# Gating before the gather, a centred qkv weight, roots by Ln and Exp, and one distance table in the head of an audio tower kernel

### Which function is being tuned?

```python
# x: (32, 375, 64); selected: 187 tokens of each sequence
scores = einsum('bnf,fo->bn', x, score_proj)
_, top_idx = top_k(scores, 187)                       # in order of score
h = take(x, top_idx) * sigmoid(take(scores, top_idx))[:, :, None]

a = layernorm(h)                                      # no scale, no shift
q, k, v = split(a @ qkv_w.T + qkv_b)                  # 8 heads of 8
q, k = q / max(norm(q), 1e-12), k / max(norm(k), 1e-12)
attn = q @ k.T * exp(min(logit_scale, log 100))
rel = sign(i - j) * log1p(abs(i - j))                 # first coordinate is 0
bias = relu(rel @ mlp1_w.T + mlp1_b) @ mlp2_w.T + mlp2_b     # (head, i, j)
h = h + softmax(attn + bias) @ v @ proj_w.T + proj_b

n = layernorm(layernorm(h)) * gamma + beta
# 8 experts (64 -> 128 -> 64, exact gelu), the two best by n @ Wr + br, softmax weights
return h + sum over e of w[e] * (gelu(n @ W1[e] + b1[e]) @ W2[e] + b2[e])
```

### What was edited?

Everything up to the first attention products is rebuilt.

- Tokens are loaded first, in whole rows of 192 values; scores are in a tile of their own, and VectorE weighs sequences 0 and 1 itself. The sigmoid is taken for all tokens before the gather, GpSimd gates them, and the gated tokens are split into a high and a low f16 part.
- `features` makes the transposed selection of both parts (128 partitions) in one f16 product per column, and `gather` the untransposed one for the moments.
- The qkv weight is multiplied with 64 (I - 1/64) twice stacked, so that the product with raw tokens is already centred; 1/sqrt and the bias are put on afterwards by VectorE (`affine`).
- Reciprocal roots in the head, and the first in the tail, are exp(-0.5 ln v) on ScalarE with one Newton round on VectorE.
- The distance table is made once, and its reversed copy is an eviction that reads backwards. The store and the fetches are issued before the experts' weights.
- Weights are turned on the host, and five on-chip transposes go.
- The sums, rankings and placings of sequences 2 and 3 stand later in VectorE's order.

```diff
-            sp.dma_start(flip16[:, :, :], shifts).then_inc(flip_loaded, 16)
-            sp.dma_start(wscore[:, :], ...)
-            for b in range(B):
-                sp.dma_start(X[:, b, :, 0:C], x_v[b, :, :, :]).then_inc(x_loaded[b], 16)
...
+            sp.dma_start(X[0:FIRST, 0, :, :], x_v[0, 0:FIRST, :, :]).then_inc(x_loaded[0], 16)
+            sp.dma_start(X[FIRST:TP, 0, :, :], x_v[0, FIRST:TP, :, :]).then_inc(x_loaded[0], 16)
+            for b in range(1, B):
+                sp.dma_start(X[:, b, :, :], x_v[b, :, :, :]).then_inc(x_loaded[b], 16)
...
+            sp.wait_ge(dist_rev, 1)
+            sp.dma_start(dist_rows[:, 2, :], dist16[:, 2, :]).then_inc(rev_stored, 16)
+            sp.wait_ge(dist_lo, 1)
+            sp.dma_start(dist_rows[:, 0:2, :], dist16[:, 0:2, :]).then_inc(dist_stored, 16)
+            sp.wait_ge(rev_stored, 16)
+            sp.dma_start(bias_q[:, :, :], shifted(2, 1, 1, ROWS, WQ)).then_inc(q_loaded, 16)
...
+            def token_root(b):                                    # ScalarE
+                t = slice(2 * b, 2 * b + 2)
+                act.wait_ge(ln_var, b + 1)
+                nc.scalar.activation(ln_l[:, t], ln_v[:, t], ACT.Ln).then_inc(ln_root, 1)
+                act.wait_ge(ln_root, 2 * b + 1)
+                nc.scalar.activation(ln_y[:, t], ln_l[:, t], ACT.Exp, scale=-0.5).then_inc(ln_root, 1)
...
+            nc.scalar.activation(dist16[:, 2, 1:1 + REL], reversed_dist, ACT.Identity,
+                                 bias=m2bs[:, :], scale=KSCALE).then_inc(dist_rev, 1)
...
+            def moments(b):                                       # VectorE
+                dve.wait_ge(gathered, b + 1)
...
+                for i in range(2):
+                    nc.vector.bn_stats(stats[:, 2 * b + i, :], hs_at[b][:, i * C:(i + 1) * C]).then_inc(hs_steps, 1)
+                nc.vector.tensor_copy(hsel[:, b, :, :].rearrange("p t f -> p (t f)"), hs_at[b]).then_inc(hs_out, 1)
...
+            def affine(b):
+                dve.wait_ge(ln_steps, NEWTON * (b + 1))
+                dve.wait_ge(qkv_ready, b + 1)
+                for half in range(2):
+                    nc.vector.scalar_tensor_tensor(qkv[:, b, half, :], qkv_at[b][0:HALF, half * 3 * C:(half + 1) * 3 * C],
+                                                   ln_y[:, 2 * b + half:2 * b + half + 1], qkv_bias[:, :], ALU.mult,
+                                                   ALU.add).then_inc(qkv_out, 1)
...
             # VectorE's order, after the first rankings
+            scale_heads(1)
+            for n in range(8):
+                split_max(0, n)
+
+            for c in range(TC):
+                rank_column(2, c)
+            for c in range(TC):
+                place_column(2, c)
+            for hh in range(4):
+                transposed_keys(1, hh)
+            gate_of(3)
             for c in range(TC):
                 rank_column(3, c)
             for c in range(TC):
                 place_column(3, c)
...
+            def features(b):                                      # TensorE
+                pe.wait_ge(onehot_done, TC * (b + 1))
+                pe.wait_ge(hi_done, b + 1)
+                pe.wait_ge(lo_done, b + 1)
...
+                for c in range(TC):
+                    last = mm(turned_at[b], Xg16[:, b, c, :], onehot[:, b, c, :], start=c == 0, stop=c == TC - 1)
+                last.then_inc(turned, 1)
...
+            scores_row(1)
+            pe.wait_ge(ident_ready, 1)
+            keep_awake(12)
+            features(0)
+            gather(0)
+            keep_awake(8)
+            queries_keys_values(0)
+            keep_awake(8)
+            features(1)
+            gather(1)
+            keep_awake(8)
+            queries_keys_values(1)
+            scores_row(2)
+            keep_awake(8)
+            transpose_heads(0)
+            keep_awake(12)
...
+            logits(0, 0)
+            logits(0, 1)
             transpose_heads(1)
+            logits(0, 2)
+            features(2)
+            gather(2)
+            logits(0, 3)
+            scores_row(3)
+            logits(0, 4)
+            logits(0, 5)
+            row_max(1, 0)
+            queries_keys_values(2)
...
+    centre = np.tile(XSCALE * (np.eye(C) - 1.0 / C), (1, 2)).astype(np.float32)
```

More of the change, by code:

```diff
@@ L32 @@
 QW = 32
[L33 removed]
+FIRST = 120
+LENBIG = 2.0 ** 40
+EXP_LN = "natural_log_exp_and_others"
+ON_DVE = 2
 CHUNKS = ((0, 2), (2, 1), (3, 1))
@@ L39, with root @@
 POOL_TILES = 6
-NORMED = 1 + RSQRT
-LENGTHS = 3 + RSQRT
+NEWTON = 3
+XSCALE = 64.0
 GATES = 16
 MAXTILES = 2 * max(count for _, count in CHUNKS)
[L46 to L53, removed]
+def root(c):
+    return RSQRT if c else NEWTON
 def chunk_tiles(c):
@@ L66, in normed @@
 def normed(c):
-    return sum(4 * tiles(k) + 3 + RSQRT for k in range(c))
+    return sum(4 * tiles(k) + 3 + root(k) for k in range(c))
 def passed(eng, sem, value):
@@ new lines, in gate_exps, with high_tokens, turned_tokens @@
+            def gate_exps(b):
+                act.wait_ge(score, b + 1)
+                nc.scalar.activation(egate[:, b, :], score_of[:, b, :], ACT.Exp, scale=-1.0).then_inc(gate_exp, 1)
+            def high_tokens(b):
+                act.wait_ge(gated, b + 1)
+                nc.scalar.activation(Xg16[:, b, :, 0:C], Xg[:, b, :, :], ACT.Copy).then_inc(hi_done, 1)
+            def turned_tokens(b):
+                act.wait_ge(turned, b + 1)
+                if b >= ON_DVE:
+                    act.wait_ge(gathered, b + 1)
+                nc.scalar.activation(hT16[:, b, :], turned_at[b], ACT.Copy).then_inc(turned_out, 1)
@@ new lines, in token_root, with squares @@
+            def token_root(b):
[4 more added lines that the diff above has]
+                nc.scalar.activation(ln_y[:, t], ln_l[:, t], ACT.Exp, scale=-0.5).then_inc(ln_root, 1)
+            def squares(b):
+                act.wait_ge(qkv_out, 2 * (b + 1))
+                nc.scalar.activation(sq[:, b, :, :], qkv[:, b, :, 0:2 * C], ACT.Square).then_inc(squared, 1)
@@ L529, in _ @@
+            nc.scalar.activation(qk_scale[:, 0, :], ls[:, :], ACT.Exp).then_inc(scale_ready, 1)
+            squares(0)
+            turned_tokens(1)
+            length_root(0)
+            token_root(1)
             high_parts(0)
             repeated_parts(0)
-            normed_tokens(1)
-            queries_keys_values(1)
+            squares(1)
+            gate_exps(2)
+            gate_exps(3)
             transposed(0)
-            gathered_tokens(2)
+            length_root(1)
+            high_tokens(2)
@@ L538, in _ @@
             queries_less_max(0)
-            for u in range(3):
-                exps(0, u)
-            high_parts(1)
+            exps(0, 0)
+            exps(0, 1)
+            transposed(1)
+            exps(0, 2)
+            turned_tokens(2)
             exps(0, 3)
-            repeated_parts(1)
+            high_tokens(3)
             exps(0, 4)
-            transposed(1)
+            token_root(2)
             exps(0, 5)
-            normed_tokens(2)
             exps(0, 6)
-            queries_keys_values(2)
+            squares(2)
             exps(0, 7)
-            queries_keys_values(3)
+            turned_tokens(3)
             queries_less_max(1)
+            length_root(2)
+            token_root(3)
+            squares(3)
             exps(1, 0)
@@ new lines, in _, with weigh_tokens @@
+            for b in range(B):
+                nc.vector.memset(stack[:, b, :, 0, :, 3 * D:QW], 0.0)
+                nc.vector.memset(stack[:, b, :, 1, :, 3 * D:QW], 1.0)
+            nc.vector.memset(onT[C:C + 1, :], 1.0).then_inc(const_dve, 1)
+            h_tiles = hsel[:, :, :, :].rearrange("p b t f -> p (b t) f")
+            def weigh_tokens(b):
+                dve.wait_ge(x_loaded[b], 32 if b == 0 else 16)
+                nc.vector.tensor_tensor(prod[:, b, :, :], X[:, b, :, :],
+                                        wscore[:, :].rearrange("p (o f) -> p o f", o=1).broadcast_to([TP, TC, C]),
+                                        ALU.mult).then_inc(weighed, 1)
@@ new lines, in sum_score, with gate_of @@
+            def sum_score(b):
+                if b < ON_DVE:
+                    dve.wait_ge(weighed, b + 1)
+                else:
+                    dve.wait_ge(products, b + 1 - ON_DVE)
+                nc.vector.tensor_reduce(score_of[:, b, :].rearrange("p (c o) -> p c o", o=1), prod[:, b, :, :], AX.X,
+                                        ALU.add).then_inc(score, 1)
+            def gate_of(b):
+                dve.wait_ge(gate_exp, b + 1)
+                nc.vector.tensor_scalar(egate[:, b, :], egate[:, b, :], 1.0, None, ALU.add).then_inc(gate_one, 1)
+                dve.wait_ge(gate_one, b + 1)
+                nc.vector.reciprocal(gate[:, b, :], egate[:, b, :]).then_inc(gate_done, 1)
@@ L772, in norm_step @@
                                             ALU.add).then_inc(norm_steps, 1)
+                elif root(c) == NEWTON:
+                    if k == 1:
```

(88 more changed lines are left out.)

544 lines of the change are left out of this document (264 added, 280 removed).

### What does the profiler show before the change?

One profiled execution on the slowest core, in us unless ns is written; L12 is line 12 of the kernel. 1 busy time (PEld: TensorE's weight loads), 2 busy tenths in 40 slices (PEclk: granted clock), 3 DMA queues, 4 the chain that ended last, 5 costly groups with the idle time before them and its releaser, 6 DMA issues. The chain is left out here.

```text
span 117.7 us, 2465 instructions; the slowest of 8 cores (113.1 to 117.7 us)
## 1 busy us (share of the span) xinstructions
PE 100.0 (85%) x843; PEld 71.5 (61%) x843; DVE 90.6 (77%) x371; ACT 50.2 (43%) x133; POOL 30.6 (26%) x63
## 2 busy tenths in 40 slices
PE   2806999999685897979889988999899999999950
PEld 2803463899572275757248644875587587888840
DVE  4605958996979989355984788578979889999993
ACT  4100232303167303764238813553577965727330
POOL 7945173000040000300003590000000004757730
PEclk9995555559999755599999999999999999999995
DMA  1223170002893000000000000000000000000000
GB/s 23 25 46 86 20 170 0 3 12 56 151 143 51 0 6 0 6 0 0 0 6 0 0 0 0 0 6 0 0 0 8 0 0 6 8 8 11 18 12 16
DMA packets 8220, 2.63 MB, mean 22 GB/s; under 512 B 5531, under 2 KB 8196, under 8 KB 8208
## 3 DMA queue, kind: packets, MB, share of 16 engines
q1 hardware_dynamic: 7098, 2.47, 11.5%
q10 hardware_dynamic: 1110, 0.01, 0.5%
HBM read 2.27 MB, written 0.21 MB: 21 GB/s over the span
## 5 line engine op out<-in xcount | busy, mean ns | idle before, releaser
L737 DVE TENSOR_REDUCE stack<-s 94x2 f16<-94x374 f32 x32 | 17.1, 546 | 4.1 <-PE s L1110 3.8
L446 ACT ACTIVATE P<-s 94x376 f32<-94x376 f32 (+1 forms) x32 | 15.2, 478 | 8.2 <-PE s L1138 8.0
L1135 PE MATMUL s<-bias_k,flip 96*94 96x376 f16 (+1 forms) x64 | 17.5, 358 | 1.0 <-ACT qT L439 0.7
L372 POOL TENSOR_TENSOR yw<-yw 94x256 f32<-94x256 f32 (+2 forms) x18 | 9.1, 504 | 30.9 <-DVE yw L848 29.9
L1108 PE MATMUL s<-bias_q,flip 96*94 96x374 f16 x32 | 11.8, 368 | 3.5 <-DVE stack L737 2.0
L346 POOL TENSOR_TENSOR stack<-qn,stack 94x128 f16<-94x128 f32 x8 | 3.2, 424 | 44.1 <-ACT stack L421 44.1
L1236 PE MATMUL s<-ident 128*128 128x128 f16 (+1 forms) x114 | 11.9, 276 | 2.3 <-POOL ident L315 2.3
L1236 PEld LDWEIGHTS s<-ident 128*128 128x128 f16 (+1 forms) x114 | 10.9, 143 | 2.6 <-POOL ident L315 2.3
L493 ACT ACTIVATE hT<-s,b1c 128x188 f32<-128x188 f32 x32 | 11.2, 419 | 3.1 <-PE s L1202 2.9
L1138 PE MATMUL s<-qT,kT 128*94 128x188 f16 (+1 forms) x64 | 11.4, 262 | 0.0
L1110 PE MATMUL s<-kT,qT 128*94 128x374 f16 x32 | 11.1, 347 | 0.0
(11 more groups left out here) (174 smaller groups left out, 190.7 us busy)
## 6 DMA issues: line engine op xcount, KB each, us to landing
w1raw<-in_L_ffn_W_dram SPq DMA_DIRECT2D x2, 256.0 KB
bias_k<-dist_rows_dram SPq DMA_DIRECT2D x2, 212.2 KB, 7.9
bias_q<-dist_rows_dram SPq DMA_DIRECT2D x1, 421.5 KB, 6.8
X<-in_x_dram SPq DMA_DIRECT2D x4, 93.8 KB
w<-in_L_ffn_W_dram SPq DMA_DIRECT2D x1, 256.0 KB
out_dram<-yo SPq DMA_DIRECT2D x4, 23.5 KB
out_dram<-yo SPq DMA_DIRECT2D x4, 23.2 KB
flip<-shifts_dram SPq DMA_DIRECT2D x1, 52.9 KB, 2.0
```

The source lines that it names most:

```text
L372: nc.gpsimd.tensor_tensor(yw[:, m, 0:half, :], yw[:, m, 0:half, :], yw[:, m, half:2 * half, :], ALU.add).then_inc(y_sum, 1)
L446: nc.scalar.activation(P[0:rows, pair, 2 * k:2 * k + 2, :].rearrange("p j l -> p (j l)"), s2[0:rows, 512 * k:512 * k + 2 * LQ], ACT.Exp, s ...
L737: nc.vector.tensor_reduce(stack[:, b, half, 0, 2 * j:2 * j + 2, 24:25], s1[0:HALF, 512 * (n % 2):512 * (n % 2) + 2 * NSEL].rearrange("p (h ...
L1135: mm(s2[0:rows, at:at + 2 * LQ].rearrange("p (h l) -> p h l", h=2), flip16[:, r, 0:rows], bias_k[:, h0:h0 + 2, shear + r:shear + r + LQ], ...
```

### How fast was the old version?

| | |
|---|---|
| time, median of 3 runs | 118.85 us (117.55 to 119.56) |
| the profiled execution's own time | 119.45 us |
| its span on the slowest core (core 1) | 117.7 us |
| spans of the 8 cores | 113.1 to 117.7 us |
| mean granted TensorE clock of the cores | 0.871 to 0.985 |
| TensorE busy (matmul) | 100.0 us, 85% |
| VectorE busy | 90.6 us, 77% |
| ScalarE busy | 50.2 us, 43% |
| GpSimd busy | 30.6 us, 26% |

### Faster or slower?

The kernel now needs 3.6% more time.

The changed kernel takes 122.44 us (median of 4 runs, 121.20 to 122.73) where the kernel before takes 118.66 us beside it (117.55 to 119.56): a ratio of 1.0355, with a 95% interval of 1.0215 to 1.0494. It is slower. The forecast was 108 us. The typical core lost less than the slowest: the median over all cores and runs is 117.1 us, against 115.2 to 115.8 in the runs of the kernel before that were made beside the experiments, while the slowest core, which sets the time, lost nearly 4 us.

What follows compares the result with a forecast made beforehand. The prediction took a serial chain ahead of sequence 0's first row-maximum product as the bound. It summed 118.85 - 13 (earlier first product) + 3 (moved rankings) - 0.5 (tail root) = 108 us, range 104 to 113.

Steps and rivals of the forecast that it cites:

- a serial chain: Ahead of sequence 0's first row-maximum product: a serial chain, no engine's throughput, binds; scores summed at 9.25 us, product at 36.14.
- The first product comes near 23 us, 13 us earlier: Sequence 0's first row-maximum product: the shortened chain of 17 us after a score sum at about 6 us starts it then.
- The term for the distance table: Ahead of the first product: table evicted near 12 us, stored in about 1.6, fetched in 6.8, so ready near 21 us.
- The compute chain itself: From score sum at about 6 us to first product: ranking, gathering, moments, roots, scaling, keys and handovers, 17 us in all.
- 3 us come back: Moved rankings, placings, gathers cost about 5 us VectorE, 2 us TensorE; much runs under sequence 0's eight logits, 3 us charged.
- Later stages are bound by TensorE and barely change: Stages after the head: TensorE is busy 18 of 20 us, so their time hardly changes.
- The rival, priced at 10 us: Clock stays near 0.63 where it had 1.00; 18 us of matmuls take 10 more, 118 us; within 2% had chance 0.04.
- the chance of 0.01 given to slower: Whole kernel: chances were 0.95 faster, 0.04 within 2%, 0.01 slower.
- a thinner head: Stretch ahead of the first product: less work there would leave TensorE's granted clock near 0.63, as between 36 and 50 us.
- One root less in the tail gives 0.5 us: Tail of the kernel: one changed reciprocal root saves about 0.5 us.

### Why was the prediction wrong?

The forecast was 108 us and faster; the kernel took 122.4 us, 3.5% slower. **The main cause: the chains of sequences 2 and 3 (ranking, gating, gathering, moments, root, affine step) now run in the middle of sequence 1's attention, where TensorE waits for links of them and for exponentials and outputs that stand behind them in the queues of ScalarE and VectorE, and its clock falls behind the waits; the experts' weights, now loaded behind the distance table, hold ScalarE up on top of it.** The two middle stretches of sequence 1 took 10.7 and 14.8 us where they had taken 6.25 and 8.1, which is 11.1 us more against 7.6 us won ahead of them (medians of the cores of one execution each). With small products in TensorE's waits and the weights' loads issued earlier, nothing else changed, the new kernel took 114.8 us, a ratio of 0.959 (0.950 to 0.967) to the kernel before.

Step by step:

- *What bounds the head, all that stands ahead of the first row-maximum product, is a serial chain, and the change shortens it.* Right. The first row-maximum product came at 27.56 us instead of 34.06 (medians of the cores), with less work on VectorE and TensorE.
- *The first product comes near 23 us, 13 us earlier.* Too much: on the slowest cores it was 27.97 instead of 36.14, 8.2 us. The term for the distance table was too small: by the forecast its store goes out near 12 us and its fetch near 13.6; on core 5 the store went out at 15.04 and the fetch at 19.61, since the queue waits first for the other two rows of the table, and it took 8.1 us where 6.8 was read. With the fetch freed from that wait alone, it left at 15.8 us on core 0, yet the first product came only 1 us earlier there, not earlier at all by the median of the cores, and the time fell by 0.8 us. The compute chain itself needed until 26.9 us on core 5, 19.7 us behind the score sum at 7.22, where 17 us behind 6 was forecast: the split heads were ready at 22.95 us, but in TensorE's order the scores of sequence 2 and eight small products stood ahead of their transposition, which ran at 24.80 us.
- *Of that, 3 us come back, as the moved rankings run under eight logits of sequence 0.* **This is the step that failed.** It counted busy time (5 us of VectorE, 2 of TensorE) and asked whether there was room for it. What it cost were handovers: selection on TensorE, moments on VectorE, Ln and Exp on ScalarE, the affine step on VectorE, squares on ScalarE, sums on VectorE, in queues that also carry the row maxima and the exponentials of sequence 1. TensorE waited 1.56, 0.57 and 1.86 us for them on core 5. With small products in all its long waits and the clock at 1.00 the two stretches still took 10.1 and 12.06 us, 3.9 us more each than before. With the weights early as well the lengths are the same, and core 4 shows TensorE held for 4.84 us in the first, ahead of three products of sequences 2 and 3, and for 3.90 us in the second, ahead of a logits product and the normed outputs: there ScalarE had stood 2.05 us at squares of sequence 3 with finished logits behind them, and VectorE 1.93 us at a length root, with the division of the outputs behind it. The 3 us charged thus became 7.8 us at full clock and 11.1 with the clock as granted. The order of the rankings wasn't the fault: put back ahead of the first row maxima they left the time at 122.0 us, and with small products in the waits at 120.0.
- *Later stages are bound by TensorE and barely change.* From sequence 2 on that is so (14.98 against 14.83 us, then 36.38 against 36.42). The stretch just before, behind the row maxima of sequence 1, was taken to be such a stage and wasn't: 14.76 us against 8.11.
- *The rival, priced at 10 us: the clock stays low through the stretch that had 1.00.* It happened, and the chance of 0.01 given to slower was far too small. The clock was 0.50 from 53.5 to 70.3 us. Its price, read from the kernel with all long waits filled, is 0.6 us in the first of the two middle stretches and 2.7 in the second, not 10. The reason given for it (a thinner head) isn't borne out: the low stretch followed open waits in the middle. With small products in the first three of them it moved from 53.5 to 60 us on core 5 and the time stayed at 122.4 us. With squares of sequence 3 put behind an exponential on top, two new waits of 1.3 and 1.8 us stood open on core 4, the low stretch lasted 17 to 20.5 us on four cores and the time rose to 125.5 us.
- *One root less in the tail gives 0.5 us.* This term missed too: it gave nothing that can be seen: 36.38 against 36.42 us from the last row maximum to the end.
- *Not in the forecast: the place of the experts' loads.* They were issued at 12.9 us before and at 23.7 us after, while the DMA engines of core 5 were busy 1% of the time from 10 to 20 us. ScalarE waits for them 0.55 to 4.48 us, by core, and copies the queries for the first logits only afterwards. Issued early, with small products in the waits, they gave 5.3 us; issued early alone, 1.7; the small products alone gave 2.3. The two together gave 7.6 us, more than their sum of 4.0. The cores differ in both, and the time is that of the slowest core: at the median core the three steps gave 3.1, 0.5 and 2.9 us, and 6.0 together.

By the Trainium skill, page "TensorE: Matmul & The Clock Gate", section "What's actually happening", the array's clock passes through a gate that is opened by recent activity of the array and has two positions. The traces agree: stretches lie at 0.50 or at 1.00, with values between where a window spans both, and with small products in its long waits the clock is 1.00 from 50 to 70 us on seven of eight cores, where it had been 0.50 to 0.60 on all. The same page, section "Architectural detail", says that the queues of ScalarE and VectorE are strictly first in, first out; the trace agrees, as with small products in its long waits TensorE still waited 3.65 us for the queries of the first logits, while ScalarE stood at weights that they don't use.

What stays open: no run moved the chains of sequences 2 and 3 out of the middle as a whole, and none kept the length and token roots on VectorE, where the kernel before had them. That the 3.9 us in each middle stretch are the price of these handovers is read from the waits in the trace and not from such a run, and how much of it belongs to the roots on ScalarE and how much to the place of the chains isn't known.

### What carries over to other kernels?

When a change moves a chain of small steps over several engines into a stretch that is bound by one of them, don't ask whether the busy time fits; write down each handover and what stands ahead of it in each queue, since the bound engine can wait at any of them. A wait of TensorE of one to two microseconds in a dense stretch may cost the clock behind it as well, as it did here after several of them, and filling it with products that nobody reads is a cheap way to find out how much that is. When a load moves behind another, look up who uses it and what stands behind the user in its queue, and compare all cores: with the loads early and the waits filled a spread of 6.4 us became one of 0.8 us. A spread doesn't name its cause, though; with the rankings moved up, three cores ran over 5 us longer because of the clock. So look at which stretch differs between the cores.

### What did the runs show of the hardware?

- The low clock lasted far longer than the waits ahead of it. On core 5 of the changed kernel TensorE stayed at 0.50 for 16.8 us in which it was busy 16.1 us; the waits that came ahead of it were 1.56, 0.57 and 1.86 us within 10 us. Not every such wait is followed by it: with all long waits filled and the weights early, one of 1.35 us was left, and the clock stayed at 1.00 up to 70 us on all eight cores.
- Filling some of the waits didn't help while the next was open: with 54 small products in three waits the time was 122.38 us against 122.44, and on core 5 of both kernels the clock fell 6.5 us later, behind the next wait (1.78 us).
- Fetching the bias rows (421.5 KB) took 5.5 to 7.6 us in the kernel before, 4.7 to 8.7 in the changed one, 4.3 to 7.2 with the fetch issued earlier and 4.6 to 7.1 with small products and early weights, by core, with the same amount. Times of one core, as the 6.8 and 8.1 us above, don't show a difference between kernels. What sets them was not looked into.
